# Gated cross-attention block: x for the query side brought in features first and normalised there, instead of turned on TensorE

### Which function is being tuned?

```python
def _layernorm(x, axis=-1, eps=1e-05):
    m = jnp.mean(x, axis=axis, keepdims=True)
    v = jnp.var(x, axis=axis, keepdims=True)
    return (x - m) / jnp.sqrt(v + eps)
...
    # attention, q = _layernorm(x), k = v = ctx_1024
    qh = split_heads(q @ Wq + bq)
    kh = split_heads(k @ Wk + bk)
    vh = split_heads(v @ Wv + bv)
    scores = jnp.einsum('bhqd,bhkd->bhqk', qh, kh) / jnp.sqrt(jnp.float32(dk))
    attn = jax.nn.softmax(scores, axis=-1)
    ctx = jnp.einsum('bhqk,bhkd->bhqd', attn, vh)
    return ctx @ Wo + bo
...
    # experts: top 8 tokens of each expert by softmax over the tokens, two layers with GELU, scattered back
...
x = x + jnp.tanh(g_xattn[0]) * attention(_layernorm(x), ctx_1024)
x = x + jnp.tanh(g_ffn[0]) * experts(_layernorm(x))
```

### What does the change do?

x of batch b+2 is still loaded tokens first, but only for its sums, and into the buffer of the context (batch 1 into a spare one). A second load of the same x comes features first. Mean and inverse deviation of the 256 tokens are written to a small DRAM scratch (16 bytes from each partition) and read back as rows that every partition holds. VectorE subtracts the one row and multiplies by the other (steps 8 and 10), both read with a step of 16 bytes, ScalarE makes the high half of all 1,024 columns in one copy (step 11) and VectorE the low half (step 14). The eight transposes of x on TensorE and the reading of their result from bank M go, except for batch 0. The high half of the context moves from VectorE to one ScalarE copy (step 5), its low half on VectorE to steps 6 and 7; the context is loaded one batch ahead instead of two.

```diff
     xt = sh.over("xt", merged_at, [P, TT, D])
+    xf_raw = xt[:].rearrange("p t n -> p (t n)").rearrange("p (k t) -> p k t", k=KC)
     xT = sh.over("xT", merged_at + TT * D, [P, 2, KC, T], F32R)
     ct = sh.over("ct", biases_at, [P, KC, T])
+    x_nat = ct[:].rearrange("p k t -> p (k t)").rearrange("p (t n) -> p t n", t=TT)
     cT = sh.over("cT", biases_at + TT * D, [P, 2, KC, T], F32R)
...
+    x_one = x2T_own[:, 1, :, :].rearrange("p k t -> p (k t)").rearrange("p (t n) -> p t n", t=TT)
     x2T = [x2T_own[:, qq, :, :] for qq in range(GB - 1)] + [x2T_last]
-    lg = sb("lg", [P, T])
+    rows = sb("rows", [P, 2, T])
+    lg = rows[:, 0, :]
+    pickedT = rows[:, 1, :].rearrange("p (a t) -> p a t", a=TT)
+    row = rows[:].rearrange("q a t -> q (a t)").rearrange("q (p t j) -> q j t p", t=TT, j=2)
...
         def step(b, g, k):
             prep = has(b, -1, B - 1)
+            ahead = has(b, -1, B - 2)
+            if ahead:
+                after(sp, xT_lo, 2 * (b + 2))
+                sp.dma_start(xf_raw, xf[b + 2]).then_inc(xf_in, 16)
+            if has(b, 0, B - 1):
+                after(sp, n1_sum, min(2 * (b + 3), 2 * B))
+                sp.dma_start(ct[:], ctx[b + 1]).then_inc(c_in, 16)
+            if ahead:
+                after(sp, n1_step, 4 * (b + 3))
+                after(sp, rows_in, 16 * (b + 1))
+                sp.dma_start(rows_dram, ln1[:, 12:12 + 2 * TT]).then_inc(rows_out, 16)
             if prep:
                 after(sp, q_lo, 2 * (b + 2))
-                for j in range(2):
-                    after(sp, score, H * b + 4 * j + 4)
-                    fill_stack(j, q_stack, 0, (0, 1, 0, 1), q_in[j])
+                after(sp, score, H * b + 4)
+                fill_stack(0, q_stack, 0, (0, 1, 0, 1), q_in[0])
+            if ahead:
+                after(sp, rows_out, 16 * (b + 2))
+                after(sp, r_m, g if k else g - 1)
+                sp.dma_start(rows[:].rearrange("p a t -> p (a t)"),
+                             rows_dram.rearrange("(a p) j -> a (p j)", a=1).broadcast_to([P, 2 * T])).then_inc(rows_in, 16)
+            if prep:
+                after(sp, score, H * b + 8)
+                fill_stack(1, q_stack, 0, (0, 1, 0, 1), q_in[1])
             if isinstance(b, int) and b == B - 2:
                 sp.wait_ge(q_mm, 2 * B)
                 pieces_to(0, 1)
-            if has(b, -2, B - 2):
+            if has(b, -1, B - 3):
                 after(sp, cT_lo, 2 * (b + 2))
-                sp.dma_start(ct[:], ctx[b + 2]).then_inc(c_in, 16)
+                sp.dma_start(x_nat, x[b + 3]).then_inc(x_in, 16)
             if prep:
                 after(sp, score, H * b + 12)
                 fill_stack(2, q_stack, 0, (0, 1, 0, 1), q_in[2])
-            if has(b, -2, B - 3):
-                after(sp, xT_mm, 2 * (b + 3))
-                load(xt, x[b + 3], x_in)
             if prep:
                 after(sp, k_hi, 2 * (b + 2))
                 fill_stack(0, k_stack, 2, (0, 0, 1, 1), k_in[0], (0, 1))
...
         load(ct, ctx[0], c_in)
         sp.dma_start(raw[1], wk).then_inc(load_w[1], 16)
         sp.dma_start(raw[2], wv).then_inc(load_w[2], 16)
+        sp.dma_start(x_one, x[1]).then_inc(x_one_in, 16)
         sp.dma_start(bo_row, bo.rearrange("(a n) -> a n", a=1)).then_inc(bo_in, 16)
         sp.dma_start(raw[3], wo).then_inc(load_w[3], 16)
-        sp.wait_ge(xT_mm, 2)
-        load(xt, x[1], x_in)
         run_batches(sp, step)
         sp.wait_ge(v_mm, 2 * B)
...
+        def high_half_ctx(n):
+            after(act, c_in, 16 * (n + 1))
+            after(act, v_mm, 2 * n)
+            copy(cT[:, 0, :, :].rearrange("p k t -> p (k t)"), ct[:].rearrange("p k t -> p (k t)")).then_inc(cT_hi, 2)
+        def high_half_x(n):
+            after(act, n1_out, 2 * (n + 1))
+            after(act, q_mm, 2 * n)
+            copy(xT[:, 0, :, :].rearrange("p k t -> p (k t)"),
+                 xf_raw.rearrange("p k t -> p (k t)")).then_inc(xT_hi, 2)
...
                     copy(mergedT[:].rearrange("p a t -> p (a t)"), M[:, :]).then_inc(r_mtout, 1)
+                if s == 5 and has(b, 0, B - 1):
+                    high_half_ctx(b + 1)
                 if s == 9 and attn:
                     scale(b, 0)
+                if s == 11 and ahead:
+                    high_half_x(b + 2)
                 if s in (13, 14) and fin:
                     i = s - 13
                     after(act, lg_mm, g if k else g - 1)
...
     def _(dve):
-        def norm_sums(n, t, src, tile, s_sum, s_mom):
+        def norm_sums(n, t, src, tile, s_sum, s_mom, passed_rows=0):
             nc.vector.bn_stats(tile[:, 6 * t:6 * t + 6], src[:, t, :]).then_inc(s_sum, 1)
             if t == TT - 1:
                 after_apart(dve, s_sum, 2 * n + 2, passed)
+                after_apart(dve, rows_out, passed_rows, passed)
                 for t in range(TT):
                     nc.vector.bn_aggr(tile[:, 12 + 2 * t:14 + 2 * t], tile[:, 6 * t:6 * t + 6]).then_inc(s_mom, 1)
-        def norm_step(n, tile, guess, s_step):
+        def norm_step(n, tile, guess, s_step, inverse):
             var, y, a = tile[:, 13:16:2], tile[:, 22:24], tile[:, 24:26]
...
+        def norm_apply(n, src, tile, s_step, s_out, dst=None, inverse=30, pitch=1):
             after(dve, s_step, 4 * n + 4)
             for t in range(TT):
                 nc.vector.tensor_scalar((src if dst is None else dst)[:, t, :], src[:, t, :], tile[:, 12 + 2 * t:13 + 2 * t],
-                                        tile[:, 30 + t:31 + t], ALU.subtract, ALU.mult).then_inc(s_out, 1)
+                                        tile[:, inverse + pitch * t:inverse + pitch * t + 1], ALU.subtract, ALU.mult).then_inc(s_out, 1)
         def split_ctx(n, i):
...
+        def low_half_ctx(n, i):
+            after(dve, cT_hi, 2 * n + 2)
+            after(dve, v_mm, 2 * n)
+            nc.vector.tensor_tensor(cT[:, 1, 2 * i:2 * i + 2, :], ct[:, 2 * i:2 * i + 2, :], cT[:, 0, 2 * i:2 * i + 2, :],
+                                    ALU.subtract).then_inc(cT_lo, 1)
+        def spread_row(j):
+            return row[:, j, :, :].unsqueeze(1).broadcast_to([P, 2, TT, P])
+        def chunk(i):
+            return xf_raw[:, 2 * i:2 * i + 2, :].rearrange("q c (t p) -> q c t p", t=TT)
+        def centre(n, i):
+            after(dve, xf_in, 16 * n)
+            after(dve, rows_in, 16 * n)
+            nc.vector.tensor_tensor(chunk(i), chunk(i), spread_row(0), ALU.subtract).then_inc(centred, 1)
+        def stretch(n, i):
+            after(dve, centred, 2 * n)
+            nc.vector.tensor_tensor(chunk(i), chunk(i), spread_row(1), ALU.mult).then_inc(n1_out, 1)
+        def low_half_x(n, i):
+            after(dve, xT_hi, 2 * n + 2)
+            after(dve, q_mm, 2 * n)
+            nc.vector.tensor_tensor(xT[:, 1, 2 * i:2 * i + 2, :], xf_raw[:, 2 * i:2 * i + 2, :],
+                                    xT[:, 0, 2 * i:2 * i + 2, :], ALU.subtract).then_inc(xT_lo, 1)
         def low_half_qk(b, i, kind):
             hi, lo = ((q_hi, q_lo), (k_hi, k_lo))[kind]
...
                 if s in (6, 8) and fin and (s, k) != (6, 1):
                     add_residual(b - 1, q, (s - 6) // 2)
-                if s in (2, 6) and prep:
+                if s in (6, 7) and has(b, 0, B - 1):
+                    low_half_ctx(b + 1, s - 6)
+                if s in (2, 6) and b == -1:
                     after(dve, v_mm, 2 * (b + 1))
                     after(dve, c_in, 16 * (b + 2))
                     split_ctx(b + 1, (s - 2) // 4)
                 if s == 6 and k == 1 and fin:
                     add_residual(b - 1, q, 0)
-                if s in (10, 12) and ahead:
-                    after(dve, q_mm, 2 * (b + 2))
-                    both_halves(b + 2, (s - 10) // 2, xT, xT_mm, xT_hi, xT_lo)
+                if s in (8, 10) and ahead:
+                    centre(b + 2, (s - 8) // 2)
+                if s == 10 and ahead:
+                    for i in range(2):
+                        stretch(b + 2, i)
+                if s == 14 and ahead:
+                    for i in range(2):
+                        low_half_x(b + 2, i)
                 if s == 0 and fin:
                     invert(b - 1, 1)
...
                         after(dve, turned, H * B)
                         norm_apply(b - 1, x2[:, q, :, :], ln2, n2_step, n2_out, x2_end)
                 if s in (0, 1) and ahead:
-                    after(dve, x_in, 16 * (b + 3))
-                    norm_sums(b + 2, s, xt, ln1, n1_sum, n1_mom)
+                    if b == -1:
+                        after(dve, x_one_in, 16)
+                    else:
+                        after(dve, x_in, 16 * (b + 2))
+                    norm_sums(b + 2, s, x_one if b == -1 else x_nat, ln1, n1_sum, n1_mom, 16 * (b + 1))
                 if s == 4 and ahead:
-                    norm_step(b + 2, ln1, n1_guess, n1_step)
-                if s == 7 and ahead:
-                    norm_apply(b + 2, xt, ln1, n1_step, n1_out)
```

(53 more changed lines are left out.)

### What did one profiled run look like?

One profiled execution on the slowest core, in us unless ns is written; L12 is line 12 of the kernel. 1 busy time (PEld: TensorE's weight loads), 2 busy tenths in 40 slices (PEclk: granted clock), 3 DMA queues, 4 the chain that ended last, 5 costly groups with the idle time before them and its releaser, 6 DMA issues.

```text
span 2132.9 us, 38516 instructions
## 1 busy us (share of the span) xinstructions
PE 1841.1 (86%) x13626; PEld 1307.1 (61%) x13626; DVE 1232.3 (58%) x2501; ACT 961.5 (45%) x3069; POOL 148.4 (7%) x196
## 2 busy tenths in 40 slices
PE   6999999999999999999999999967766667667654
PEld 5788888888878888888888888732111111111123
DVE  5788888788878878888888878641000000000025
ACT  3667666666666666766666666630000000000000
POOL 0010011010010010001001101000000000000000
PEclk9999999999999999999999999989788888888865
DMA  7466566555556656656655655779999999999999
GB/s 218 114 165 158 133 152 170 145 151 146 153 150 155 152 151 151 150 138 168 156 135 148 167 149 145 228 283 419 430 426 425 432 426 422 428 430 422 428 342 391
DMA packets 102488, 519.93 MB, mean 244 GB/s; under 512 B 23005, under 2 KB 23261, under 8 KB 78366
## 3 DMA queue, kind: packets, MB, share of 16 engines
q1 hardware_dynamic: 85772, 459.70, 66.0%
q0 software_dynamic: 11856, 40.38, 5.6%
q10 hardware_dynamic: 4698, 17.76, 2.1%
HBM read 344.99 MB, written 38.40 MB: 180 GB/s over the span
## 4 chain that ended last, share of the span: by engine, by line
PE 59%; DMA 23%; DVE 11%; issue 4%; ACT 2%; SPq 1%; DVEq 0%; POOL 0%; ACTq 0%
DMA ring<-L_ffn_w_in 22%; PE A L729 14%; PE A L738 14%; PE TP L778 8%; PE O L790 5%; PE S L768 5%; PE A L1082 4%; PE M L721 3%; DVE xr L1051 2%; DVE negmax L599 2%; PE M L748 1%; SPq L106 1%; DVE pT L612 1%; PE M L816 1%; PE A L1085 1%
## 5 line engine op out<-in xcount | busy, mean ns | idle before, releaser
L395 ACT ACTIVATE pr<-S,negmax 128x256 f32<-128x256 f32 x1024 | 478.5, 473 | 445.3 <-DVE negmax L599 433.9
L599 DVE TENSOR_REDUCE negmax<-S 128x2 f32<-128x512 f32 x512 | 351.7, 687 | 189.9 <-PE S L768 186.4
L778 PE MATMUL TP<-ident,pr 128*128 128x128 f32 x2048 | 307.6, 273 | 1.1 <-ACT pr L395 1.0
L1082 PE MATMUL A<-ring,hT 128*32 128x512 f32 x1024 | 176.2, 851 | 109.4 <-DMA ring<-L_ffn_w_in 107.0
L778 PEld LDWEIGHTS TP<-ident,pr 128*128 128x128 f32 x2048 | 237.3, 140 | 1.9 <-ACT pr L395 1.2
L729 PE MATMUL A<-xT,w_q 128*128 128x256 f32 x1536 | 218.2, 293 | 3.8 <-DVE w_q L689 3.8
L729 PE MATMUL A<-cT,w_k 128*128 128x256 f32 x1536 | 216.0, 291 | 4.3 <-DVE cT L544 3.0
L768 PE MATMUL S<-k_stack,q_stack 128*128 128x256 f32 x1024 | 210.7, 287 | 9.3 <-issue 3.9
L738 PE MATMUL A<-w_o,oT 128*128 128x512 f32 x768 | 210.6, 409 | 0.7 <-DVE oT L590 0.6
L738 PE MATMUL A<-w_v,cT 128*128 128x512 f32 x768 | 208.4, 407 | 0.0
L729 PEld LDWEIGHTS A<-xT,w_q 128*128 128x128 f32 x1536 | 194.9, 194 | 16.5 <-issue 12.4
(11 more groups left out here) (137 smaller groups left out, 2102.4 us busy)
## 6 DMA issues: line engine op xcount, KB each, us to landing
ring<-L_ffn_w_in SPq DMA_DIRECT2D x136, 1024.0 KB, 27.4
ring<-L_ffn_w_in SPq DMA_DIRECT2D x30, 4096.0 KB, 34.6
q_stack<-qk SPq DMA_DIRECT2D x512, 128.0 KB, 2.3
k_stack<-qk SPq DMA_DIRECT2D x512, 128.0 KB, 2.4
xt<-x_in SPq DMA_DIRECT2D x32, 512.0 KB, 3.6
ct<-ctx_in SPq DMA_DIRECT2D x32, 512.0 KB, 3.8
x<-x_in POOLq DMA_DIRECT2D x32, 512.0 KB, 4.9
x_scratch<-x POOLq DMA_DIRECT2D x32, 512.0 KB, 3.4
```

Source lines behind the costliest of these rows:

```text
L395: last = nc.scalar.activation(pr[:, s % 2, q, :], S[s % 2][:, T * q:T * q + T], ACT.Exp, bias=negmax[:, s % 2, q:q + 1], accum_out=den[:, ...
L599: nc.vector.reduce_max(negmax[:, s % 2, :], S[s % 2][:, :].rearrange("p (q t) -> p q t", q=TT), axis=AX.X, negate=True).then_inc(maxed, 1)
L778: last = turn(TP[hh % 2][:, T * kt + P * qt:T * kt + P * qt + P], pr[:, hh % 2, qt, P * kt:P * kt + P], ident[:])
L1082: last = mm(OP[n][B * c:B * c + B, :], hT[:, n, s, B * c:B * c + B], ring[:, PER * n + KC + c, D * s:D * s + D], start=(s == 0), stop=(s = ...
```

### How long did it take before?

| what | value |
|---|---|
| median of 3 runs | 2128.51 us (2126.81 to 2135.94) |
| profiled execution, own time | 2134.71 us |
| span of the profile | 2132.9 us |
| PE busy (matmul) | 1841.1 us, 86% |
| DVE busy | 1232.3 us, 58% |
| ACT busy | 961.5 us, 45% |
| POOL busy | 148.4 us, 7% |
| chain that ended last | PE 59%, DMA 23%, DVE 11%, issue 4%, ACT 2% |
| HBM read and written | 344.99 MB and 38.40 MB |

### Did it help?

Change in run time: +0.58%.

The changed kernel takes 2145.12 us (median of 5 runs, 2142.31 to 2146.64) beside 2133.38 us for the kernel before on the same chip: ratio 1.0058, 95% interval 1.0042 to 1.0073. It is slower by about 12 us (0.6%).

The account below looks back on a forecast made before the run. The prediction took TensorE to bound the kernel where the change acts: 2128.5 us, less 32 for the turns, plus 9 for late maxima, gives 2106 us, range 2088 to 2142.

Parts of the forecast that it names:

- The price of the new passes: DVE per batch: loses 3.4 us, gets two centring and two scaling passes, 3.2 us at 801 ns each; stays near 34.5 us.
- the strongest way to the other side: Slow 16-byte-step passes (1.2 us) or a late DRAM trip delay DVE; TensorE waits 1.6 us a batch; 2147 us; slower: 0.19.
- TensorE as what sets the time: Stretch 700 to 1290 us: TensorE, busy 583.3 of 590 us, sets the time where the change acts.
- the turns' 1.03 us for a batch: Eight turns of x leave TensorE: 0.59 and 0.44 us in the chain of waits, 32 us saved over 31 batches.
- The added ACT work: Two copies of 1,024 columns add at most 2.6 us a batch, ACT going from 28.1 to 30.7 us, not the limit.
- About 0.3 us for a batch back in late maxima.: New passes crowd steps 8 to 14 in the in-order queues of DVE and ACT, giving back 9 us in all.
- The second load of x and the trip through DRAM: The load adds 17 MB with DMA at 0.60 and costs nothing; the trip was a risk if landing after step 8.

### Why was the prediction wrong?

**Main cause.** The kernel became slower because centring and scaling read their row with a step of 16 bytes. Each of the four passes of a batch took 1.09 to 1.10 us; with a step of 4 bytes and nothing else changed they took 0.69 us, and the kernel 2123.2 instead of 2145.1 us. The kernel before took 2133.2 us beside them. The added 1.6 us for a batch fall into a stretch (steps 8 to 13) in which DVE has no gap, so the maximum of head 12 comes late, then ACT's exponentials of heads 12 and 13 and its copy of x2 (the second normalised x) out of bank M. TensorE waits for the copy at step 14, which grew from 3.73 to 4.62 us, and already at step 12, of 2.54 us, for the pass of DVE that empties a projection's bank behind the scaling (6.3 us in all). With the 4-byte step, step 12 fell to 2.07 us in all batches and its wait was gone, and step 14 to 3.88 us in a quarter of them. In the others step 14 stayed above 4.5 us, as DVE now came to step 11 during GpSimd's add of the output bias and stood still. So of the 50 us that the longer passes add to DVE's work (4 x 0.40 us in 31 batches), 22 reached the kernel's time.

The Trainium skill, in "SBUF — State Buffer", section "Door 1: The DMA port swizzle", says that SBUF is read in lines of 16 bytes and that accesses which each cross to a new line pay a penalty. The two runs agree with it: 0.40 us more for 512 columns when each element of the second operand lies in a line of its own. Steps between 4 and 16 bytes were not tried.

**The price of the new passes: the step that failed first.** The prediction took 0.80 us for each centring and scaling pass from DVE's pass for the context's low half, 3.2 us for a batch, and so found DVE's work about unchanged. They took 4.4 us. It named half as slow again, 1.2 us each and 2147 us in all, as the strongest way to the other side; that is close to what came (1.09 us, 2145 us). The 0.80 us was itself a mean over two things: that pass took 0.69 us, except in a few cases beside GpSimd's adds, where it took 1.67 us.

**TensorE as what sets the time, so that the turns' 1.03 us for a batch are gained in full.** This step failed as well. With six of the eight turns left out of the kernel before, steps 10 and 12 became 0.66 us shorter in each batch, which should have given 20 us; the kernel took 2130.6 beside 2133.2 us, with an interval that includes no change. TensorE was busy for 583 of 590 us, but the share hid small waits at step 13 for DVE's normalised x2, and these grew from 8.4 to 20.8 us as the turns went. The chain of waits named the turns, for it shows only what ended last; DVE's work ran beside it with next to no slack. The 1.03 us (0.59 and 0.44 us in that chain) were also too much: in the changed kernel without waits there, steps 10 and 12 are 0.39 and 0.43 us shorter than before, since the projection behind the turns of step 10 takes 1.63 us without them and 1.44 us with them. That is 0.82 us for a batch, 25 us instead of 32.

**Where the turns' worth went.** In the kernel before, leaving out six of the eight turns gave 2.6 us. With DVE's halves of x at steps 10 and 12 cut from 512 to 16 columns it gave 8 us (2126.1 to 2118.1 us). With GpSimd's adds of the output bias cut to 16 columns instead it gave 10 us (2112.5 to 2102.4 us). So a part was held by GpSimd, whose adds make DVE stand still just where it comes sooner: the time by which DVE's instructions beside an add are longer than their like rose from 24.5 to 32.2 us when the turns went. A further part, 0.34 of 0.66 us for a batch, came back at step 13 even with GpSimd out of the way, by DVE's own order (the maximum of head 12 and the halves of x stand ahead of x2). The run with the halves cut bears this out in part: without the turns TensorE's wait for x2 was 20.8 us with whole halves and 3.1 us with cut ones, where a wait for ACT's copy of x2 of 11.1 us took its place. The 8 and 10 us were measured in different runs, each good to about 4 us, and are no terms of one sum.

**The added ACT work.** The prediction held that 2.6 us more for ACT would not set the time by their sum. ACT's copies took 1.06 and 1.09 us. With the one of x cut to 16 columns the changed kernel took 2142.7 us, 2.4 us less, which is within the noise; with the 4-byte step the same cut gave 4.6 us. It is a small cost. The copy of the context was not tried by itself.

**"About 0.3 us for a batch back in late maxima."** The mechanism, both queues run in order and crowd steps 8 to 14, was right; the size was not. The forecast was 23 us faster than before, the result 12 us slower. Of the 34 us between them the step of 16 bytes is 22, by its run. Some 10 of the other 12 go by this measure to GpSimd's adds, a term that the prediction did not have: with the 4-byte step the changed kernel is 10 us faster than the one before, and 20 us faster when the adds are short in both.

**The second load of x and the trip through DRAM.** They cost nothing that shows in the waits: in the changed kernel no wait of DVE for the rows is among its waits, and with the 4-byte step it is 1.4 us in all. The reads from HBM rose by 24 MB (344.99 to 369.37 MB) and not by the 17 MB of x alone; the rows, read by all 128 partitions, are about 8 MB of it by an estimate from the edit. The share of DMA in the stretch rose from 0.60 to 0.65.

**The batches with routing.** DVE's second low half of the context moved behind the residual of x, which waits there up to 2.5 us for GpSimd's add. TensorE's step 8 grew from 2.10 to 3.07 us in these batches and step 9 shrank from 2.94 to 2.55 us, about 0.6 us in each of 7 batches. With short adds step 8 is back at 2.10 us. The prediction had no term for it.

**What the change was worth at best.** With the 4-byte step alone, 10 us faster than before. With GpSimd's adds short in both kernels, 2112.5 to 2092.8 us, 20 us: near the 23 us of the prediction, but only in a kernel that leaves out work, and with turns worth 0.82 us and not 1.03. The passes with a 4-byte step took wrong values of mean and deviation; a layout of the scratch that has each row contiguous, which they would need, was not tried, and its write would have pieces of 4 bytes.

### What carries over to other kernels?

Before a saving on the busiest engine is booked, ask who is next at the same steps: leave the work out of the kernel as it is, which here gave 2.6 us for 20 us of shorter steps. When an operand is read with a step, price the pass from one with that step, and a mean duration from a group is first split by whether another engine ran beside it. A queue that runs without a gap for six steps passes added work on to the engines that wait for it, whatever its share over the batch: here 22 of 50 us. When one holder-up is removed, look for the next at the same place: with the shorter passes DVE ran into GpSimd's adds, which it had mostly missed before.

### What did the runs show of the hardware?

A DVE pass over 512 fp32 columns with its second source at a step of 16 bytes took 1.09 us, at 4 bytes 0.69 us, though that source was broadcast over two blocks. DVE's pass for the context's low half, with two SBUF sources and no broadcast, took 0.683 us, so the broadcast cost nothing that shows.

While GpSimd added two SBUF tensors (1.3 us for 512 columns), DVE instructions with both sources in SBUF that came during an add stood still until it was over: 0.16 us became 1.22 us on two columns, 0.69 us became 1.67 us on 512. With the adds cut to 16 columns no DVE instruction beside them was over 0.15 us longer than its like. A cast from SBUF to SBUF grew from 0.42 to 1.01 us. The other way round, GpSimd's adds took 1.31 us on average before and 1.41 us in the changed kernel, whose DVE has the longer passes; that these are the reason was not tested. The Trainium skill, in "SBUF — State Buffer", section "Who interferes with whom", says that a DVE instruction with two SBUF inputs contends with a GpSimd instruction that reads SBUF, that the ports they share are an exclusive lock, and that the order of issue decides who blocks. The traces agree, by these numbers.
